# A new order of operations within the pipeline steps of a two-layer attention kernel, and five late sums on other engines

### What is the reference?

```python
xn = layernorm(x) * w + b
q, k, v = xn @ Wq + bq, xn @ Wk + bk, xn @ Wv + bv     # k and v masked by token
q = softmax(q, over the features of a head)
k = softmax(k, over the tokens)
y = q @ (k.T @ v)                                       # per head
scale, shift = split(silu(cond) @ W_emb + b_emb)
h = layernorm(y) * (1 + scale) + shift
x = x + silu(h) @ W_out + b_out
```

### What was edited?

The loop of each engine is split: `step_one` for the items of the first layer, `step` for those of the second, each with an order of its own. In the second layer GpSimd takes the film shift of an item ahead of the power and the normalisation of the next one, ScalarE takes the tanh ahead of the exponential of q, and VectorE takes the residual ahead of x's offset and the low part of z ahead of the sums of k. In the list of last steps the residual sums of items 25 to 29 leave VectorE: ScalarE copies the scaled output bank into a free tile (three places in the raw weights of layer 0), and GpSimd adds the copy to x. The film shifts of items 28 and 29 go from VectorE to GpSimd. The operations and their shapes are otherwise as they were.

```diff
-    SCALE_ON_DVE, SHIFT_ON_DVE = LAST - 2, LAST - 4
+    SCALE_ON_DVE, SHIFT_ON_DVE = LAST - 2, LAST - 2
     ASIDE = (LAST - 3, LAST - 1)
+    COPIED = range(LAST - 7, LAST - 2)
+    COPIES = 3
...
+        def out_read(j):
+            if j in COPIED:
+                return (o_copied, j - COPIED.start + 1)
+            return (x_new, j + 1 if j < COPIED.start else j + 1 - len(COPIED))
+
+        def summed(j):
+            return (x_late, j - COPIED.start + 1) if j in COPIED else out_read(j)
+
+        def out_copy(a):
+            return part(w_raw[0], (a.index - COPIED.start) % COPIES, N)
```

SyncE: store:

```diff
-                    sp.wait_ge(x_new, a.index + 1)
+                    sp.wait_ge(*summed(a.index))
...
+            def copy_out(a):
+
+                j = a.index
+                act.wait_ge(o_done, j + 1)
+                if j - COPIES in COPIED:
+                    act.wait_ge(*summed(j - COPIES))
+                nc.scalar.activation(out_copy(a), out_bank(a), ACT.Copy, scale=1.0 / OUT_SCALE).then_inc(o_copied, 1)
```

ScalarE, second layer and last steps:

```diff
             def step(s):
-                do(exp_q, item(s, 6))
-                if s == 17:
-                    qv_weights_high(1)
                 do(half_tanh, item(s, 9))
+                do(exp_q, item(s, 6))
...
                 exp_k(at(31))
+                exp_k_turned(at(30))
                 exp_q_turned(at(30))
-                exp_k_turned(at(30))
...
                 g_high(at(27))
+                exp_q(at(31))
                 half_tanh(at(28))
-                exp_q(at(31))
+                copy_out(at(25))
+                exp_q_turned(at(31))
                 g_high(at(28))
-                exp_q_turned(at(31))
+                copy_out(at(26))
                 half_tanh(at(29))
                 g_high(at(29))
+                copy_out(at(27))
                 half_tanh(at(30))
                 half_tanh(at(31))
                 turned_g_high(at(30))
+                copy_out(at(28))
+                copy_out(at(29))
                 turned_g_high(at(31))
...
+            def add_copied_out(a):
+
+                j = a.index
+                pool.wait_ge(o_copied, j - COPIED.start + 1)
+                pool.wait_ge(x_plus_ready, j + 1)
+                pool.tensor_tensor(sequence_of(a), sequence_of(a), out_copy(a), ALU.add).then_inc(x_late, 1)
```

GpSimd, the loop (second layer):

```diff
-                do(k_scaled_heads, item(s, 4))
                 do(x_power, item(s, 1))
+                do(film_shift, item(s, 7))
                 do(y_power, item(s, 6))
-                if s == 18:
-                    qv_weights_low(1)
-                if s == 16:
-                    k_weights_low(1)
                 do(normalise_y, item(s, 6))
-                do(film_shift, item(s, 7))
-                do(add_out_bias, item(s, 1))
+                do(k_scaled_heads, item(s, 4))
                 do(film_scale, item(s, 6))
+                if s == 18:
+                    qv_weights_low(1)
+                do(add_out_bias, item(s, 1))
                 do(x_variance, item(s, 0))
...
                 film_scale(at(28))
-                add_out_bias(at(31))
+                film_shift(at(28))
                 y_power(at(29))
                 normalise_y(at(29))
                 film_scale(at(29))
+                film_shift(at(29))
                 y_power(at(30))
                 normalise_y(at(30))
                 y_power(at(31))
                 normalise_y(at(31))
+                add_copied_out(at(25))
...
+                add_copied_out(at(29))
```

VectorE, the loop (second layer):

```diff
                 do(gate, item(s, 8))
                 do(q_maximum, item(s, 4))
+                do(residual, item(s, 10))
                 do(x_offset, item(s, 1))
-                do(residual, item(s, 10))
                 do(q_shift, item(s, 4))
...
                 do(y_statistics, item(s, 5))
+                do(z_low, item(s, 1))
                 do(k_sums, item(s, 3))
                 do(y_aggregate, item(s, 5))
-                do(z_low, item(s, 1))
```

VectorE, last steps:

```diff
-                film_shift(at(28))
+                gate(at(27))
                 y_variance(at(29))
-                gate(at(27))
                 q_maximum(at(31))
                 att_scale(at(30))
                 q_shift(at(31))
                 g_low(at(27))
-                residual(at(25))
                 att_scale(at(31))
                 gate(at(28))
                 y_sums(at(30))
-                film_shift(at(29))
                 y_divide(at(30))
+                y_statistics(at(30))
                 g_low(at(28))
-                y_statistics(at(30))
-                residual(at(26))
+                y_aggregate(at(30))
                 y_sums(at(31))
-                y_aggregate(at(30))
+                y_variance(at(30))
                 y_divide(at(31))
-                y_variance(at(30))
+                gate(at(29))
                 y_statistics(at(31))
-                gate(at(29))
                 y_aggregate(at(31))
-                residual(at(27))
```

TensorE: what frees the output bank, and the loop (first layer):

```diff
-                    pe.wait_ge(x_new, j - 1 if j - 1 in ASIDE else j)
+                    pe.wait_ge(*out_read(j - 2 if j - 1 in ASIDE else j - 1))
...
+                do(project_qv, item(s, 3), 0)
+                do(project_qv, item(s, 3), 1)
+                do(attend, item(s, 4), item(s, 5))
...
```

More of the change, by code:

```diff
@@ L198, in two_layers @@
         x_plus_ready, o_done, x_new, out_out = map(sem, ("x_plus_ready", "o_done", "x_new", "out_out"))
+        o_copied, x_late = map(sem, ("o_copied", "x_late"))
         block = ctx.enter_context(nc.Block())
@@ L405, in first_steps, with step_one @@
                 turn_z_high(at(9))
+            def step_one(s):
+                do(mask_row, item(s, 7))
+                do(turn_g_high, item(s, 13))
+                do(film_rows_of, item(s, 10))
+                do(turn_g_low, item(s, 13))
+                do(turn_z_low, item(s, 6))
+                do(turn_z_high, item(s, 6))
             def step(s):
+                do(mask_row, item(s, 7))
                 do(film_rows_of, item(s, 10))
[L410 to L413, removed]
                 do(turn_g_high, item(s, 13))
@@ L417, in step @@
                 do(turn_z_low, item(s, 6))
+                if s == 24:
+                    store_film_rows(1)
+                do(store, item(s, 18))
             def last_steps():
@@ L429, in _ @@
             first_steps()
-            for s in range(16, 43):
+            for s in range(16, 22):
+                step_one(s)
+            for s in range(22, 43):
                 step(s)
@@ L741, in first_steps, with step_one @@
                 v_masked(at(7), 0)
-            def step(s):
+            def step_one(s):
+                do(half_tanh, item(s, 9))
                 do(exp_q, item(s, 6))
+                do(v_masked, item(s, 5), 1)
                 if s == 17:
                     qv_weights_high(1)
-                do(half_tanh, item(s, 9))
-                do(v_masked, item(s, 5), 1)
-                do(scale_exp_k, item(s, 5))
                 if s == 15:
@@ L753, in step @@
                 do(exp_q_turned, item(s, 6))
+                if s == 12:
+                    out_weights_high(1)
+                do(x_normalise, item(s, 2))
+                do(g_high, item(s, 9))
+                do(z_high, item(s, 2))
+                do(exp_k_turned, item(s, 5))
+                if s == 16:
+                    k_weights_high(1)
+                do(exp_k, item(s, 4))
+                do(v_masked, item(s, 4), 0)
+            def step(s):
+                do(half_tanh, item(s, 9))
+                do(exp_q, item(s, 6))
                 if s == 19:
                     film_rows(1)
+                do(v_masked, item(s, 5), 1)
+                do(scale_exp_k, item(s, 5))
+                do(exp_q_turned, item(s, 6))
                 do(g_high, item(s, 9))
@@ L761, in step @@
                 do(v_masked, item(s, 4), 0)
-                if s == 16:
-                    k_weights_high(1)
-                if s == 12:
-                    out_weights_high(1)
             def last_steps():
+                half_tanh(at(25))
                 exp_q(at(28))
-                half_tanh(at(25))
                 v_masked(at(29), 1)
+                scale_exp_k(at(29))
+                exp_q_turned(at(28))
                 g_high(at(25))
-                exp_q_turned(at(28))
-                scale_exp_k(at(29))
+                half_tanh(at(26))
                 exp_k_turned(at(29))
                 exp_k(at(30))
-                half_tanh(at(26))
                 v_masked(at(30), 0)
@@ L802, in last_steps @@
                 turned_g_high(at(30))
+                copy_out(at(28))
+                copy_out(at(29))
                 turned_g_high(at(31))
             first_steps()
-            for s in range(12, 34):
+            for s in range(12, 18):
+                step_one(s)
+            for s in range(18, 34):
                 step(s)
@@ L975, in first_steps, with step_one @@
                 film_scale(at(3))
-            def step(s):
+            def step_one(s):
```

(101 more changed lines are left out.)

### What does the profiler show before the change?

How to read it: one execution, slowest core, us unless ns; L and a number is a source line. 1 busy time by engine, 2 the same in 40 slices (tenths; PEclk the granted TensorE clock), 3 DMA queues, 4 the chain that set the end, 5 groups by cost and what they waited for, 6 DMA issues and landing times.

```text
span 282.6 us, 8947 instructions
## 1 busy us (share of the span) xinstructions
PE 263.6 (93%) x2772; PEld 189.7 (67%) x2772; DVE 264.9 (94%) x872; ACT 217.9 (77%) x497; POOL 217.1 (77%) x294
## 2 busy tenths in 40 slices
PE   3889999999999999999999999999999999999665
PEld 2346767666777577777777767777777777776543
DVE  3679999999999998999999999999999999999983
ACT  1557987886787789887799989999999999797320
POOL 1056589999999999999999888888988886694230
PEclk9999999999999999999999999999999999999979
DMA  6995358974956887566559764595575699977863
GB/s 221 372 336 145 80 129 163 187 124 100 183 115 130 133 132 111 95 132 78 132 124 127 146 119 115 109 154 115 133 119 122 138 164 156 157 166 173 177 187 113
DMA packets 84929, 41.77 MB, mean 148 GB/s; under 512 B 65617, under 2 KB 79121, under 8 KB 84882
## 3 DMA queue, kind: packets, MB, share of 16 engines
q1 hardware_dynamic: 77794, 33.07, 62.1%
q10 hardware_dynamic: 7088, 8.13, 9.4%
HBM read 21.68 MB, written 4.29 MB: 92 GB/s over the span
## 4 chain that ended last, share of the span: by engine, by line
POOL 32%; PE 32%; issue 17%; DVE 8%; DMA 7%; ACT 2%; POOLq 1%; ACTq 0%; DVEq 0%; SPq 0%
PE ps_qv L1777 11%; POOL y_z L892 7%; POOL h_half L240 6%; POOL x_all L923 5%; PE ps_k L1758 5%; POOL h L245 4%; POOL y_rstd L867 4%; PE ps_eo L1812 4%; PE ps_y L1904 4%; POOL x_rstd L858 3%; PE ps_eq L1857 2%; DMA m_row<-mask_rows 2%; DMA x_all<-in_x 2%; DMA mask_rows<-m_add 2%; PE ps_eo L1795 2%
## 5 line engine op out<-in xcount | busy, mean ns | idle before, releaser
L1777 PE MATMUL ps_qv<-w_hi,zt_hi 128*128 128x512 f16 x128 | 48.8, 381 | 0.6 <-DVE q_sub L1273 0.5
L1777 PE MATMUL ps_qv<-w_hi,zt_lo 128*128 128x512 f16 x128 | 48.5, 379 | 0.0
L1777 PE MATMUL ps_qv<-w_lo,zt_hi 128*128 128x512 f16 x128 | 48.5, 379 | 0.0
L923 POOL TENSOR_TENSOR x_all<-x_all,row_b 128x512 f32<-128x512 f32 x32 | 41.2, 1289 | 0.3 <-ACT z L522 0.2
L867 POOL TENSOR_TENSOR y_rstd<-y_ve,neg_half 128x2 f32<-128x2 f32 x32 | 22.5, 703 | 24.0 <-DVE y_ve L1357 24.0
L892 POOL TENSOR_SCALAR y_z<-y_n,y_neg,y_rstd 128x256 f32<-128x256 f32 x64 | 37.3, 591 | 2.9
L240 POOL TENSOR_TENSOR h_half<-y_z,film_ab 128x512 f32<-128x512 f32 x30 | 38.3, 1278 | 0.2
L858 POOL TENSOR_TENSOR x_rstd<-x_ve,neg_half 128x2 f32<-128x2 f32 x32 | 24.1, 753 | 17.7 <-DVE x_ve L235 15.8
L245 POOL TENSOR_TENSOR h<-h_half,film_ab 128x512 f32<-128x512 f32 x28 | 35.8, 1277 | 0.2
L1758 PE MATMUL ps_k<-zt_hi,w_hi 128*128 128x256 f16 x128 | 34.9, 273 | 0.7 <-DMA zt_hi<-z_hi 0.5
L563 ACT ACTIVATE ek<-k_neg,k_neg_max 128x256 f32<-128x256 f32 x64 | 31.9, 501 | 4.5 <-DVE k_neg_max L1228 4.1
(11 more groups left out here) (118 smaller groups left out, 696.9 us busy)
## 6 DMA issues: line engine op xcount, KB each, us to landing
film_ab<-film_rows SPq DMA_DIRECT2D x32, 256.0 KB, 3.5
m_row<-mask_rows SPq DMA_DIRECT2D x32, 128.0 KB, 3.7
out<-x_all SPq DMA_DIRECT2D x16, 256.0 KB, 3.1
x_all<-in_x ACTq DMA_DIRECT2D x6, 512.0 KB, 5.7
wemb<-in_w_emb ACTq DMA_DIRECT2D x8, 256.0 KB, 5.0
x_all<-in_x ACTq DMA_DIRECT2D x4, 256.0 KB, 5.2
w_raw<-in_w_in ACTq DMA_DIRECT2D x1, 768.0 KB, 5.6
w_raw<-in_w_in SPq DMA_DIRECT2D x1, 512.0 KB, 6.6
```

Of the source, the lines that this page charges most:

```text
L923: pool.tensor_tensor(by_token(sequence_of(a)), by_token(sequence_of(a)), row_b[a.layer][:, bo:bo + D].unsqueeze(1).to_broadcast([P, T, D]) ...
L1777: last = mm(part(ps_qv, t, BANK), zz[p][:, (t * C + c) * P:(t * C + c + 1) * P], w[l][:, c * W + D:(c + 1) * W], start=(n == 0), stop=(n = ...
```

### How fast was the old version?

| what | before |
|---|---|
| median of three runs | 284.36 us (283.23 to 284.56) |
| the profiled execution's own time | 284.62 us |
| its span | 282.6 us |
| TensorE matmul busy | 263.6 us (93%) |
| VectorE busy | 264.9 us (94%) |
| ScalarE busy | 217.9 us (77%) |
| GpSimd busy | 217.1 us (77%) |
| chain that ended last, by engine | GpSimd 32%, TensorE 32%, issue 17%, VectorE 8%, DMA 7%, ScalarE 2% |

### What was predicted before the run?

The prediction took TensorE and VectorE, both without gaps, to bound the second layer's loop, and VectorE's work to hold up the end. 284.4 us less 0.5 (loop) less 1.1 (end) gave about 282.8 us, range 280.8 to 284.6.

### Faster or slower?

The kernel needs nearly the same time, 0.5% more.

The changed kernel took 285.36 us (median of 20 runs, 283.56 to 286.23), the kernel before 284.09 us beside it (20 runs, 282.2 to 286.68). The ratio is 1.005, with a 95% interval of 1.003 to 1.0069: the change makes the kernel slower by half a per cent, and 285.36 us lies above the range that was given.

A forecast was written before the change was run, and what follows sets the result against it.

The forecast's parts named there:

- no engine has room left: Second-layer loop: TensorE and VectorE both busy for all 25.00 us from 210 to 235 us, GpSimd with 3.70 us free.
- A new order removes no work from VectorE, so it can give back at most 0.09 us a step: Second-layer loop: 7.57 us a step against 7.48 in the first layer, at most 1.0 us over about eleven steps.
- GpSimd's earlier film shift fills its own idle time: Second-layer loop: the earlier film shift also lets the tanh start sooner; half of 1.0 us counted, 0.5 us gained.
- The end: Last steps: two residuals and a shift, 2.0 us, leave VectorE ahead of item 30's variance; 1.1 us counted as gain.
- the sums run beside the end, on engines with time to spare: Last steps: the copies and sums of items 27 to 29 run beside the end on engines that have time.
- The other side that was named: Second layer: an operation waits on a later neighbour, eleven steps grow 0.25 us each, 286.0 us; slower by over 0.5%: 0.17.

### Why was the prediction wrong?

The forecast was 282.8 us; the changed kernel took 285.36, against 284.09 for the kernel before. The main cause, outright: the new order starts GpSimd's film shift ahead of the power of y, and there it runs beside VectorE's y_neg, a multiplication of two numbers by -1 (in each partition) that then ends only with the film shift. y_neg takes 0.65 us in place of 0.15, in a step in which VectorE has no gap. With only the film shift put back behind the normalisation, in both loops, the kernel took 282.85 us (ratio 0.9983 to the kernel before) against 285.36 us (1.005). With every new order kept and only y_neg made by a reduction instead of a multiplication, it took 280.28 us (ratio 0.9879); 2.2 us of that gain lie in the first items, where y_neg was long before the change too.

Below, a quick step is one of 7.32 us on VectorE (items 18 to 21 of the changed kernel's profile), a slow step one of 7.93 us (items 23 to 26).

- **What bounds the loop ("no engine has room left"): half right.** Both TensorE and VectorE were busy all the time before, but they weren't equal: TensorE's own step in the second layer is 7.51 us, seen wherever VectorE doesn't hold it up, and VectorE's 7.57 us set the pace. In a slow step of the changed kernel VectorE's y_neg takes 0.49 us more up to the next start than in a quick one, and its small x_shift 0.12 more; 7.32 + 0.49 + 0.12 is the 7.93 us of that step.
- **"A new order removes no work from VectorE, so it can give back at most 0.09 us a step": the bound held, the reason didn't.** TensorE allows 0.06 us a step. But VectorE's own step fell from 7.57 to 7.32 us in the quick steps. Of that, 0.18 us is x_shift, two numbers in each partition: before, it took 0.33 us and ended at 229.67 us, when the first half of GpSimd's normalisation of y (two halves, 1.10 us from 229.10) was over; in the quick steps it takes 0.15 us, started ahead of that normalisation. How long an operation takes depends on what GpSimd runs beside it, so an order does change VectorE's work, in both directions.
- **"GpSimd's earlier film shift fills its own idle time", counted as a gain of 0.5 us: this is the step that failed.** GpSimd's wait for the variance of y was also the time in which y_neg ran undisturbed: in the kernel before GpSimd stood idle from 227.41 to 228.31 us, and y_neg ran at 228.01, in 0.16 us. Moving the film shift into that wait cost 1.9 us: with it put back the kernel took 282.85 us, 0.5 us less than the kernel before beside it, though the interval of that ratio (0.996 to 1.0006) holds no change too; with it moved the kernel takes 1.9 us more than that, by the two ratios. So the 0.5 us that was forecast for the loop is what the other new orders may have given, and not the film shift.
- **Why some steps are slow and not all (read from two profiles, not tried by itself).** In the quick steps GpSimd's power of x meets VectorE's low part of z, takes 1.25 us instead of 0.70, and the film shift starts at 190.49 us, just behind y_neg at 190.47. VectorE, at 7.32 us a step, gains on TensorE: its reciprocal of the sums of y starts 1.88, 1.69, 1.50 and 1.32 us after the product of y of items 17 to 20. At 194.77 us it has caught up and must wait for the products: about 0.4 us is lost, at this wait and at one just before. Now GpSimd's power starts ahead of the low part of z (196.85 against 197.03 us), isn't held up any more, and the film shift is there first at 197.51, with y_neg behind it at 198.22. VectorE then needs 7.93 us a step, falls back behind TensorE until the lag is 2.5 us, and from there TensorE waits for VectorE. With y_neg as a reduction VectorE catches up at the same item, loses the same 0.4 us (one step of 7.74), and then stays 1.3 us behind TensorE's 7.51 us steps.
- **The end: the size of the term was wrong.** Forecast: 1.1 us, because two sums and a shift no longer stand ahead of the variance of item 30 on VectorE. With the new end alone (the five sums and two shifts moved, the lists of last steps new, every loop as before) the kernel took 283.79 us, ratio 0.9997 (0.9974 to 1.002): nothing. The variance of item 30 did come 1.6 us sooner. But "the sums run beside the end, on engines with time to spare" overlooked that GpSimd's first late sums run while VectorE makes the film scale and shift of item 31: these took 1.74 and 1.15 us in place of 0.69 and 0.68, and the gate of item 30 behind them came only 0.2 us sooner. With those sums held back both fell to 0.69 and 0.68 and the gates came 1.06 and 1.53 us sooner, but the time was 283.32 us, no different from the kernel before: the late sums then end later, ScalarE's copy of item 29 waits 0.63 us for the place that one of them frees, and the stores come later too. So ScalarE stands in the way there too. What would bring the end forward stays open.
- **The 1.2 us by which the profiled run after is shorter at the end is mostly not the change's.** There TensorE's clock stayed full; before, it was granted 0.60 and 0.55 of its full 2.4 GHz from 272 to 276 us, so mostly its lower level of 1.2 GHz, after 2.57 us without a matmul (in the run after, behind a gap of 2.58 us, it stayed up). The output products of item 29, which the chain that ended last runs through before, took 2.56 us in that run and 1.47 in the one after: 1.1 us. In the run with the new end alone the clock fell too (0.54 from 268 to 272 us, 0.60 from 272 to 276), and the end was 0.2 us shorter.
- **The other side that was named** (each of eleven steps longer by 0.25 us because an operation waits on a later neighbour, 286.0 us) had the direction, but not the cause and not the size: four of TensorE's steps grew, by 0.28 to 0.37 us over the 7.57 of before, because one operation on VectorE took longer and not because it waited for a neighbour's result.

The Trainium skill has a rule for this: on the page "SBUF — State Buffer", section "SBUF: two separate sides", it says that VectorE and GpSimd share one pair of ports, that the instruction that starts first holds it to its end while the other blocks fully, and that on VectorE's side this concerns a two-port mode, or two inputs from SBUF against a GpSimd operation that reads SBUF. The traces agree in three places: in the changed kernel y_neg ended at 222.67 us and the film shift at 222.64; with y_neg as a reduction, both small reductions beside the film shift took 0.14 us; with the new end alone VectorE's film scale, with two inputs in SBUF, took 1.74 us beside GpSimd's late sum. They don't agree everywhere. In the kernel before GpSimd's power of x and VectorE's low part of z overlap in every step of the second layer's loop, both with two inputs in SBUF, and neither is longer than elsewhere:

```profile
226.71 0.70 POOL L858 TENSOR_TENSOR x_rstd<-x_ve,neg_half 128x2 f32<-128x2 f32 x1
...
227.04 0.66 DVE L1202 SCALAR_TENSOR_TENSOR z_lo<-z,z_hi 128x512 f16<-128x512 f32 x1
```

The runs show which operations stretch beside which; that y_neg as a multiplication runs in such a two-port mode is not shown by any of them.

### What carries over to other kernels?

Before filling an idle stretch of GpSimd, look at which VectorE operations run in it now: those that stretch until a GpSimd operation ends cost VectorE the rest of that operation, however small they are, and on a VectorE without gaps that is the step. Look for small operations whose time has two levels (here 0.15 and 0.65 us), and give them a form that doesn't wait, before moving anything around them. When a step can run at two paces, look at each step and not at one: the quick steps alone (7.51 us on TensorE for 7.57) would have passed for a gain.

### What did the runs show that was not expected?

- Two forms of the same result differ: beside the same GpSimd operation a multiplication of two numbers took 0.65 us and a reduction over one element with the sign turned 0.14 us. The reduction was worth 4.8 us over the changed kernel, some 2.2 of them in its first items.
- On GpSimd a tensor_scalar of 128x256 float32 numbers with subtract and multiply took 1235 ns, with add and multiply 591 ns, and the kernel became 11% slower by it. (The number subtracted also came from another tile; the two weren't tried apart.)
- An engine that caught up with another and waited for it once, for some 0.4 us, came out in another pace: in the one profile of the changed kernel VectorE went from steps of 7.32 us through one of 8.24 to four of 7.93, to the end of the loop.
